# Output product of the conv block from the gated states, rstd applied afterwards

**Profiler page.** One profiled execution on the slowest core, in us unless ns is written; L12 is line 12 of the kernel. 1 busy time (PEld: TensorE's weight loads), 2 busy tenths in 40 slices (PEclk: granted clock), 3 DMA queues, 4 the chain that ended last, 5 costly groups with the idle time before them and its releaser, 6 DMA issues. The chain is left out here.

```text
span 316.1 us, 3879 instructions
## 1 busy us (share of the span) xinstructions
PE 244.3 (77%) x1058; PEld 145.1 (46%) x1058; DVE 228.8 (72%) x608; ACT 157.6 (50%) x282; POOL 147.9 (47%) x181
## 2 busy tenths in 40 slices
PE   0629560989759978999979998667689859989973
PEld 0316350865435645555534654444345435645431
DVE  6398979846997748697999969977575798353222
ACT  1334352447731573554643667356737654547530
POOL 4114118526346633772467726855553474324113
PEclk9999999999975999999979999999979999999997
DMA  2596000009205590092009300000600050240700
GB/s 54 149 185 110 0 0 0 2 6 217 50 2 108 111 184 0 9 213 52 3 4 210 56 2 0 2 0 5 133 0 0 22 116 0 50 103 1 165 3 18
DMA packets 18545, 18.52 MB, mean 59 GB/s; under 512 B 5350, under 2 KB 12284, under 8 KB 18524
## 3 DMA queue, kind: packets, MB, share of 16 engines
q1 hardware_dynamic: 18524, 18.28, 28.3%
HBM read 17.56 MB, written 0.72 MB: 58 GB/s over the span
## 5 line engine op out<-in xcount | busy, mean ns | idle before, releaser
L1108 PE MATMUL UP<-tok_z,up_hi 128*128 128x512 f32 x192 | 86.9, 453 | 9.1 <-DVE hidden L1026 9.0
L614 POOL TENSOR_TENSOR total<-total,weighted 128x512 f32<-128x512 f32 x40 | 52.7, 1316 | 79.7 <-DVE weighted L1050 46.7
L1264 PE MATMUL DOWN<-hidden,down 128*64 128x512 f32 x256 | 68.5, 635 | 14.3 <-DVE total L1052 9.8
L1109 PE MATMUL UP<-tok_z,up_lo 128*128 128x512 f32 x192 | 79.4, 413 | 0.0
L758 ACT ACTIVATE silu_h<-UP 128x512 f32<-128x512 f32 x64 | 38.2, 597 | 56.0 <-PE UP L1109 47.1
L1108 PEld LDWEIGHTS UP<-tok_z,up_hi 128*128 128x128 f32 x192 | 38.1, 199 | 47.9 <-issue 17.0
L1026 DVE TENSOR_TENSOR hidden<-silu_h,UP 128x512 f32<-128x512 f32 x64 | 42.7, 676 | 8.2 <-ACT silu_h L758 6.3
L1109 PEld LDWEIGHTS UP<-tok_z,up_lo 128*128 128x128 f32 x192 | 38.5, 200 | 5.8
L1264 PEld LDWEIGHTS DOWN<-hidden,down 128*64 128x64 f32 x256 | 15.2, 138 | 40.8 <-issue 36.2
L763 ACT ACTIVATE hidden<-UP,expert_bias 128x512 f32<-128x512 f32 x32 | 21.8, 681 | 14.7 <-PE UP L1109 14.6
L1050 DVE TENSOR_TENSOR weighted<-DOWN,gates_b 128x512 f32<-128x512 f32 x28 | 19.2, 685 | 4.7 <-PE DOWN L1264 4.6
(11 more groups left out here) (131 smaller groups left out, 432.6 us busy)
## 6 DMA issues: line engine op xcount, KB each, us to landing
gates_b<-gates_dram SPq DMA_DIRECT2D x6, 1024.0 KB, 10.0
gates_b<-gates_dram SPq DMA_DIRECT2D x8, 512.0 KB, 6.3
up_raw<-in_L_ffn_w_dram SPq DMA_DIRECT2D x4, 384.0 KB, 7.2
gates_b<-gates_dram SPq DMA_DIRECT2D x2, 768.0 KB, 9.0
up_raw<-in_L_ffn_W_dram SPq DMA_DIRECT2D x2, 512.0 KB, 6.2
up_raw<-in_L_ffn_w_dram SPq DMA_DIRECT2D x4, 128.0 KB, 2.8
down<-in_L_ffn_w_dram SPq DMA_DIRECT2D x1, 512.0 KB, 7.7
down<-in_L_ffn_W_dram SPq DMA_DIRECT2D x1, 512.0 KB, 5.1
```

The lines of the kernel that those rows point to most:

```text
L614: nc.gpsimd.tensor_tensor(t, t, weighted[:, q % 2, :], ALU.add).then_inc(s_sum, 1)
L1108: nc.tensor.matmul(dst, hi, z, start=True, stop=False)
L1109: return nc.tensor.matmul(dst, lo, z, start=False, stop=True)
L1264: last = nc.tensor.matmul(DOWN[k * D:(k + 1) * D, :], w, hidden[:, (2 * q + k) % 4, j, :], start=(j == 0), stop=(j == chunks - 1))
```

**Starting point.**

| | before |
|---|---|
| median of 3 runs | 318.2 us (318.06 to 318.44) |
| profiled execution | 317.94 us, span of the trace 316.1 us |
| TensorE matmul busy | 244.3 us (77%), 1058 instructions |
| VectorE busy | 228.8 us (72%), 608 instructions |
| ScalarE busy | 157.6 us (50%), 282 instructions |
| GpSimd busy | 147.9 us (47%), 181 instructions |
| chain that ended last, largest line | the gates' broadcast, 7% of the span |

**Reference program.**

```python
def conv_ref(x, in_w, in_b, out_w, out_b, gamma, beta):      # x: 16, 16, 8, 64
    feat = x @ in_w + in_b
    inp, og, fg = jnp.split(feat, 3, axis=-1)
    inp, og, lam = silu(inp), sigmoid(og), sigmoid(fg)
    ...
    state = (bidir_scan over H + bidir_scan over W)          # 16 steps each, lam and (1 - lam) * inp
    out = jnp.einsum('...hde,...hd->...he', state, og).reshape(H, W, B, D)
    mu, var = out.mean(-1, keepdims=True), out.var(-1, keepdims=True)
    out = (out - mu) * jax.lax.rsqrt(var + EPS) * gamma + beta
    return out @ out_w + out_b

x = x + conv_ref(ln(x), ...)      # layer 0
x = x + ffn0(ln(x), ...)          # 16 experts, hidden 128, silu(h1) * h2
x = x + conv_ref(ln(x), ...)      # layer 1
x = x + ffn1(ln(x), ...)          # 8 experts, hidden 256, gelu
```

**Patch.** The pair sum, the centring, gamma and the output weights are all linear, so their product is formed once at the start for each layer (`heads_w[:, l, 1, :]`). One matmul per half tile then gives the summed heads (64 columns, for the moments) and the unscaled output (64 columns) side by side in MB. VectorE multiplies the second by rstd and adds it to the rows; the bias row is added to the rows by GpSimd, in an instruction of its own. The centred copy, its scaling, the turns, ScalarE's copy and the second product are gone. B has two stages instead of six. The small products of the start move from slot 12 to slot 9, since the first B now needs what they make.

```diff
-NORM_BY_SCALAR = {"a": (4, 7), "b": (3, 4), "e": (0, 2)}
+NORM_BY_SCALAR = {"a": (4, 7), "e": (0, 2)}
-         "B": (1, 3, 3, 1, 1, 2),
+         "B": (1, 3),
...
-         "B": (1, 2, 2, 1, 3, 1),
+         "B": (1, 3),
...
-BIASES_AT = 12
+BIASES_AT = 9
...
-        heads = MB[:, 0:TILES * D].rearrange("p (i f d) -> p i f d", i=GB, f=HALF)
+        heads, outputs = (MB[:, :].rearrange("p (t k d) -> p t k d", k=2, d=D)[:, :, k, :] for k in range(2))
...
@@ gpsimd
+            def add_bias(u):
+                if u == 0:
+                    pool.wait_ge(s_biases, 1)
+                pool.wait_ge(s_norm["a"], u + 1)
+                r = group_rows(u)
+                bias = conv_bias[:, layer(u), :].unsqueeze(1).broadcast_to([P, TILES, D])
+                nc.gpsimd.tensor_tensor(r, r, by_tile(bias), ALU.add).then_inc(s_biased, 1)
             def conv(u, k):
                 if k == 0:
                     make_rstd("b", u, SCALE * SCALE * EPS_T)
+                    add_bias(u)
@@ scalar
-            def conv(u, k):
-                l = layer(u)
-                if k == 1:
-                    normalise("b", u, heads)
-                elif k == 3:
-                    act.wait_ge(s_turn["b"], u + 1)
-                    if u:
-                        act.wait_ge(s_y, u)
-                    nc.scalar.activation(heads_z[0:D, :], MB[0:D, :], ACT.Copy).then_inc(s_z["b"], 1)
@@ vector
+            def centring():
+                dve.wait_ge(s_over, 1)
+                nc.vector.tensor_scalar(centred_d[:, :], MB[0:D, 0:P], 1.0 / D, None,
+                                        ALU.subtract).then_inc(s_centred, 1)
+                for l in range(LAYERS):
+                    nc.vector.tensor_copy(heads_w[:, l, 0, :], over_d[:, :])
...
             def biases_ready():
                 dve.wait_ge(s_bias_products, 1)
-                nc.vector.tensor_copy(out_scaled[D:D + 1, :, :],
-                                      DOWN[D:D + 1, 0:LAYERS * D].rearrange("p (l d) -> p l d", d=D))
+                nc.vector.tensor_copy(conv_bias[:, :, :],
+                                      DOWN[:, 0:LAYERS * D].rearrange("p (l d) -> p l d", d=D))
+                nc.vector.tensor_copy(heads_w[:, :, 1, :],
+                                      DOWN[:, HEADS_AT:HEADS_AT + LAYERS * D].rearrange("p (l d) -> p l d", d=D))
...
-                elif k == 2:
-                    make_parts("b", u)
-                elif k == 5:
-                    dve.wait_ge(s_y, u + 1)
+                elif k == 1:
+                    dve.wait_ge(s_rstd["b"], u + 1)
+                    link(nc.vector.tensor_tensor(conv_y[:, :, :], outputs,
+                                                 rstd["b"][:, :].unsqueeze(2).broadcast_to([P, TILES, D]), ALU.mult))
+                    dve.wait_ge(s_biased, u + 1)
                     r = group_rows(u)
-                    nc.vector.tensor_tensor(r, r, by_tile(MB[:, 0:TILES * D].rearrange("p (t d) -> p t d", t=TILES)),
-                                            ALU.add).then_inc(s_conv, 1)
+                    nc.vector.tensor_tensor(r, r, by_tile(conv_y), ALU.add).then_inc(s_conv, 1)
@@ tensor, small_products
+                pe.wait_ge(s_centred, 1)
+                pe.wait_ge(s_out_w, LAYERS)
                 for l in range(LAYERS):
                     pe.wait_ge(s_small[l], 16 * 3)
+                    nc.tensor.matmul(DOWN[:, HEADS_AT + l * D:HEADS_AT + (l + 1) * D], centred_d[:, :],
+                                     out_scaled[:, l, :], start=True, stop=True)
@@ tensor, conv
-                        pe.wait_ge(s_const, 2)
+                        pe.wait_ge(s_biases, 1)
+                    weights = heads_w[:, l, :, :].rearrange("p k d -> p (k d)")
                     for t in range(TILES):
-                        last = nc.tensor.matmul(MB[:, t * D:(t + 1) * D], gated[:, t * P:(t + 1) * P], over_d[:, :],
+                        last = nc.tensor.matmul(MB[:, t * P:(t + 1) * P], gated[:, t * P:(t + 1) * P], weights,
                                                 start=True, stop=True)
                     last.then_inc(s_gturn, 1)
-                elif k == 3:
-                    ...
-                    for t in range(TILES):
-                        last = turn(MB[0:D, t * P:(t + 1) * P], norm["b"][:, t, :])
-                    last.then_inc(s_turn["b"], 1)
-                elif k == 4:
-                    pe.wait_ge(s_z["b"], u + 1)
-                    ...
-                    for t in range(TILES):
-                        last = nc.tensor.matmul(MB[:, t * D:(t + 1) * D], heads_z[:, t * P:(t + 1) * P],
-                                                out_scaled[:, l, :], start=True, stop=True)
-                    last.then_inc(s_y, 1)
```

More of the change, by code:

```diff
@@ L234, in metaformer @@
         out_raw = sb("out_raw", [D, LAYERS, D])
-        out_scaled = sb("out_scaled", [D + 1, LAYERS, D])
+        out_scaled = sb("out_scaled", [D, LAYERS, D])
+        centred_d = sb("centred_d", [D, P])
+        heads_w = sb("heads_w", [P, LAYERS, 2, D])
+        conv_bias = sb("conv_bias", [P, LAYERS, D])
         gate_raw = sb("gate_raw", [P, LAYERS, 16])
@@ L255, in metaformer @@
         rstd = {n: sb(f"rstd_{n}", [P, TILES]) for n in "abe"}
-        shift = {n: sb(f"shift_{n}", [P, TILES]) for n in "abe"}
-        norm = {n: sb(f"norm_{n}", [P, TILES, D]) for n in "abe"}
+        shift = {n: sb(f"shift_{n}", [P, TILES]) for n in "ae"}
+        norm = {n: sb(f"norm_{n}", [P, TILES, D]) for n in "ae"}
+        conv_y = sb("conv_y", [P, TILES, D])
         parts = {n: sb(f"parts_{n}", [P, TILES, 2, D]) for n in "ae"}
@@ L270, in metaformer @@
         gated = sb("gated", [P, TOK])
-        heads_z = sb("heads_z", [D + 1, TOK])
         tok_z = sb("tok_z", [P, 2, TOK], fp32r)
@@ L306, in metaformer @@
         FORGET, INPUT, OUTPUT = range(3)
-        GATE_AT, EXPERT_AT = LAYERS * D, LAYERS * (D + 16)
+        GATE_AT, EXPERT_AT, HEADS_AT = LAYERS * D, LAYERS * (D + 16), LAYERS * (D + 16) + 32
         def tiles(t):
@@ L337, in metaformer @@
         s_expert_rows = sem("expert_rows_loaded")
-        s_ones = sem("row_of_ones_ready")
+        s_centred = sem("centring_matrix_ready")
+        s_over = sem("head_sums_turned")
+        s_heads_w = sem("output_products")
+        s_biased = sem("output_bias_added")
         s_zeroed = sem("vector_rows_zeroed")
@@ L354, in metaformer @@
         s_rstd = {n: sem(f"rstd_ready_{n}") for n in "abe"}
[L355 to L359, removed]
+        s_high = {n: sem(f"high_parts_by_scalar_{n}") for n in "ae"}
+        s_norm = {n: sem(f"normalised_{n}") for n in "ae"}
+        s_parts = {n: sem(f"norm_parts_ready_{n}") for n in "ae"}
+        s_turn = {n: sem(f"norm_turned_{n}") for n in "ae"}
+        s_z = {n: sem(f"norm_columns_ready_{n}") for n in "ae"}
         s_proj = sem("projections_done")
@@ L373, in metaformer @@
         s_heads = sem("heads_ready")
-        s_y = sem("conv_output_product")
         s_conv = sem("conv_residual_done")
@@ L545, in make_rstd @@
                 pool.wait_ge(s_stats[n], u + 1)
-                if u:
+                if u and n == "b":
+                    pool.wait_ge(s_conv, u)
+                elif u:
                     pool.wait_ge(s_turn[n], u)
@@ L549, in make_rstd @@
                 last = nc.gpsimd.tensor_tensor(rstd[n][:, :], spread[n][:, :], minus_half[:, :], ALU.pow)
-                if by_scalar(n, u):
+                if n != "b" and by_scalar(n, u):
                     link(last)
@@ L666, in normalise @@
                 last.then_inc(s_norm[n], 1)
-                if n == "b":
-                    return
                 act.wait_ge(s_norm[n], u + 1)
@@ L772, in stages @@
                         scans(u, k)
-                    elif part == "B":
-                        conv(u, k)
                     elif part == "E":
@@ L853, in in_weights @@
                                         ALU.subtract).then_inc(s_conv_w, 1)
+            def centring():
[4 more added lines that the diff above has]
+                    nc.vector.tensor_copy(heads_w[:, l, 0, :], over_d[:, :])
             def out_weights(l):
                 dve.wait_ge(s_small[l], 16 * 3)
-                dve.wait_ge(s_columns, 2)
-                nc.vector.tensor_scalar(out_scaled[0:D, l, :], out_raw[:, l, :], column(l, GAMMA, D), -1.0,
+                nc.vector.tensor_scalar(out_scaled[:, l, :], out_raw[:, l, :], column(l, GAMMA, D), -1.0,
                                         ALU.mult, ALU.mult).then_inc(s_out_w, 1)
@@ L875, in make_moments @@
                 for t in range(TILES):
-                    last = nc.vector.bn_stats(stats[n][:, t, :], tile[:, t // HALF, t % HALF, :])
+                    last = nc.vector.bn_stats(stats[n][:, t, :],
+                                              tile[:, t, :] if n == "b" else tile[:, t // HALF, t % HALF, :])
                 link(last)
@@ L880, in make_moments @@
                 last.then_inc(s_stats[n], 1)
```

(30 more changed lines are left out.)

**After the run.** Slower: a run takes 2.6% more time than it did.

The change made the kernel slower: 327.06 us (325.57 to 327.81) against 318.32 us before, a ratio of 1.0264 with a 95% interval of 1.0234 to 1.0294. On a second chip it was 327.75 us against 316.19 us, 1.0344 (1.0256 to 1.0433). The profiled execution took 328.46 us, its trace spans 326.3 us (316.1 before).

A forecast was written before the change was run, and what follows sets the result against it. TensorE and VectorE were taken to share the limit in the first four groups, often the residual-to-gates chain in the last four. 318.2 - 5 (gate waits) - 2 (engine savings) + 2 (start) = 313.2 us, between 307 and 319.5.

The forecast's parts named there:

- The start loses 2 us.: Start: small products (3.3 us) ahead of the second group's projections delay later scans; 2 us lost, as first entry comes earlier.
- 5 us of the 11.2 us of waits for gates come back.: VectorE's waits for late gates, 5.8 and 5.4 us: entry norm and gates start some 5 us earlier, 5 us gained.
- The last unit's chain shrinks to 6 to 7 us.: Last group's chain after the matmul into MB: 12.6 us before, estimated at 6 to 7 us with one product left.
- TensorE, VectorE and ScalarE save 2 us; GpSimd's addition costs nothing.: All eight groups: TensorE drops 13.6 us, mostly hidden behind VectorE; 2 us gained, GpSimd's addition per group taken at nothing.
- The slower side.: VectorE's order refills gate waits, small products' 3.3 us carry to the end: 321.5 us; chance of over 0.2% slower 0.17.

**Why the prediction was wrong.**

**The main cause.** The forecast was 313.2 us, a gain of 5; measured were 327.06 us, a loss of 8.7. The change was slower because, to feed its first output product, it issued the small products of the start ahead of the second group's projections, and because its shorter B let the first group's entry and the third group's output product move forward in queues that run in order. The first expert output was weighted 7.7 us later (82.6 us against 74.9), and that delay ran to the end, where the last unit's first weighting was 10.2 us late (310.6 us against 300.4). With the small products, the first entry and the third output product back in their old slots it came at 76.2 us, and the last unit's at 303.6; with the small products alone put back the first came at 78.2 us, with the order alone at 79.5 us. The second cause is that a load of weights, which waits for GpSimd's splits, fell back against the store of unit 1's gates, was issued close ahead of it and delayed it. With that load alone issued sooner the last unit's first weighting came at 305.2 us. With the stages back in their old slots and the load that met those gates issued sooner, the new arithmetic took 318.43 us on a chip where the change took 327.75 and the kernel before 316.19: 9.3 of the 11.6 us were back, with every multiply of the change still in. How much of this the sooner load would have given the kernel before as well was not measured, so some cost of the new arithmetic may be hidden in it.

**"The start loses 2 us."** This is the step that failed. The mechanism was named, small products ahead of the second group's projections, but only a part of its cost was counted, because the first group's entry would come earlier. The delay was 5.4 us (28.49 us against 23.04 for the first projection), more than the 3.3 us that the small products had taken. And the earlier entry was counted as a gain where it was a cost: ScalarE held a finished forget product for 3.4 us behind the entry norm (done at 44.55 us, its tanh at 47.96), and TensorE stood 7.67 us before the second expert step, since the third group's product, moved from slot 3 to slot 0 of unit 0, was ahead of it in the queue while its input was not made before 69.0 us (58.7 before). The second expert step then began 9.1 us late where the first had been 2.8 us late, and the turn of the first unit's gates behind it came at 74.37 us instead of 66.68. It took both, the late input and the early slot: with the small products back but this product still in slot 0 TensorE stood only 1.70 us. The Trainium skill says in Perfetto Trace Analysis (Tensor Engine Instruction) that ScalarE, VectorE and GpSimd are strict FIFO; the 3.4 us at the tanh agree. In the kernel before, with nothing changed but the small products issued as early, the first weighting moved only 0.5 us (75.4 us), though the timed runs of that kernel, 321.81 us with 316.78 to 324.23 against 316.23 us with 312.0 to 320.4, leave a loss open.

**"5 us of the 11.2 us of waits for gates come back."** This term failed too. In layer 1 they fell from 5.4 to 1.7 us, but in layer 0 they rose from 5.8 to 11.3, so all in all they grew from 11.2 to 13.0. The gates of unit 1 were stored 5.0 us behind the issue of a 1 MB load of weights, where it had been 7.3 us, and the store landed after 4.4 us instead of 1.6. The load waits for GpSimd to split the eighth pair of expert weights, done at 104.56 us instead of 97.27. The late start alone does not explain it: with the stages back in their old slots the store was on time (104.02 us against 104.58), but the load still came 2.3 us later than before, 4.4 us ahead of the store, and the store took 3.7 us. Without GpSimd's new addition the load came 1.0 us sooner and the store took 3.4 us, so the addition is part of the 2.3 us; the other 1.3 us stood between the two kernels' splits already at 71 us (71.11 us with old slots, 69.78 before). With that load issued sooner in the change the store took 1.6 us again, and unit 0 to unit 1 took 42.0 us instead of 44.1. After the longer wait TensorE also went on at the lower clock. Timeline of the change; the second product of a 512-column pair takes 0.39 to 0.40 us at the high level (2.4 GHz) and 0.63 us at the low one (1.2 GHz):

```profile
120.89 0.40 PE L1115 MATMUL UP<-tok_z,up_lo 128*128 128x512 f32 x1
...
127.57 1.97 PE L1257 MATMUL DOWN<-hidden,down 128*64 128x512 f32 x4 [5.46 <-DVE total L1056]
...
130.06 0.63 PE L1115 MATMUL UP<-tok_z,up_lo 128*128 128x512 f32 x1
```

The granted clock was 0.83 from 120 to 140 us in the change and 1.00 before, where TensorE had stood 2.71 us at that place instead of 5.46 and these products stayed at 0.39 to 0.40 us. In the kernel with old slots and the sooner load it was 1.00 too: TensorE stood 2.68 us, and the same instructions after its wait took 1.08 and 0.39 us. The Trainium skill tells in TensorE: Matmul & The Clock Gate (HAM oscillation) of kernels whose waits for DMA drop TensorE to the low clock; the trace agrees.

**"The last unit's chain shrinks to 6 to 7 us."** Right: 6.5 us instead of 12.6. But the product started 5 us after its input was ready, and between the weightings of units 5 and 6 the earlier entries cost 4.0 us (26.2 against 22.2), which took back the 3.3 us that the units before had gained. With those entries held to their old slots that step took 21.9 us, but the steps before it grew, and the last unit's weighting came only 1.0 us sooner (302.6 against 303.6).

**"TensorE, VectorE and ScalarE save 2 us; GpSimd's addition costs nothing."** TensorE's busy time fell by 5.9 us and ScalarE's by 6.6, but VectorE's rose by 3.0. The kernel with the stages back in their old slots and the load issued sooner was still 1.006 (1.0019 to 1.0102) times before, so no such saving reached its time. With old slots and the late load, but without GpSimd's addition, the ratio was 1.0111 (1.0023 to 1.0199), against 1.0216 (1.0134 to 1.0297) with it on another chip; the intervals overlap, and the trace, taken on its slowest execution, showed no gain. What that addition costs is open; the two ratios differ by about one per cent.

**The slower side.** The strongest way to be slower was named with 321.5 us, the small products' 3.3 us carried to the end. It had the right place but less than half of the size, as it left out the queues behind.

**What to carry to other kernels.**

When a stage gets shorter in a schedule laid out ahead of time, list what moves forward with it, and ask for each moved instruction whether its input is there: one that comes too early in an in-order queue holds all behind it, here 3.4 us on ScalarE and, with an input that was late as well, 7.7 us on TensorE. Put a recurring event of both kernels side by side before looking at busy times; 7.7 of 10.2 us were lost before the 83rd microsecond, while the engines' shares of the span moved by four points at most (TensorE 77% to 73%). Work folded into the start is not free because it is done once: here it began before the second group's projections and made them 5.4 us late. And look at what a load waits for: one that comes a few microseconds later can meet a small transfer that the next stage needs.

**What was not expected of the hardware.**

A gates' store of 32 KB landed after 1.6 us when a 1 MB load had been issued 7.3 us ahead of it on the same queue, after 3.4 us with 5.5 us between them (no addition on GpSimd), after 4.4 us with 5.0 (the change) and after 3.7 us with 4.4 (all old slots). An output product with 128 columns took 1.16 us for its eight instructions where 64 columns took 1.10, both at the high clock. Timed runs of one kernel on one chip spread over 8 us (312.0 to 320.4 us for the kernel before), so effects of 1 to 3 us could be told only from stage times in the traces.
